# Ranking the edges of a graph kernel: places picked by a maximum and by relu sums straight from PSUM, ten columns at a time

## The chip, the cores and the metric

The kernel runs on one core of a Trainium2 chip. The metric is device time in microseconds (us) of one execution, start to end, on that core. Three runs before the change gave 7806.35, 7808.56 and 7811.46 us; the median, 7808.56 us, is the time before. A separate execution was recorded by the hardware profiler.

## The reference, cut to what matters

Two layers of a graph network run one after the other over 12,500 nodes (160 features each) and 200,000 edges. Each layer normalises the nodes, gathers a row per edge, multiplies it with weights that a small two-layer network makes from the edge's attributes, and adds the rows up by node:

```
edge_index = jnp.stack([src, dst])
h = jnp.maximum(_layernorm(x, axis=-1), 0.0)
x = x + _L0_gnn_ref(h, ..., edge_attr_4, edge_attr_10, src, dst, ...)   # gathers by src, segment_sum by dst
h = jnp.maximum(_layernorm(x, axis=-1), 0.0)
x = x + _L1_gnn_ref(h, edge_attr_3, edge_attr_64, ..., edge_index)      # gathers by dst, segment_sum by src
return x
```

`setup_inputs` sorts the edges by `dst` and leaves `src` in random order. The first layer sums by `dst`, where neighbours lie together; the second sums by `src`, and for that the kernel works out for each edge the place that it would have if the edges were sorted by the block of 128 nodes in which its `src` lies. Nothing in the reference does this sorting; it is the kernel's own means.

## The kernel before, in words

The program (`program`) is a row of stages. Each stage allocates its tiles and semaphores, runs its engines, and ends in a barrier of all engines (`Names.clear`), so no stage overlaps the next. The order is: constants, weights, an examination of `dst`, `count_edges` and `rank` for `src`, the edge records, (only if `dst` is unsorted: the same for `dst`), tables of groups, and then the two layers with a stage between them. Only constants, `count_edges` and `rank` are touched.

There are nb = 98 blocks of 128 nodes. The edges, padded, fill 128 partitions by 1570 columns. `examine_destinations` finds that `dst` is sorted, and the second pair of `count_edges` and `rank` is not run.

*`count_edges`* makes, for every class of columns and every block, the number of edges. Columns fall into 2 * RANKED = 10 classes (column modulo 10). VectorE makes one-hot codes of the low and the high part of each block number, TensorE multiplies them in 157 matmuls into one PSUM bank (L345), VectorE takes out what belongs to each class, spreads it, TensorE sums it over the partitions (L353) and VectorE copies it to `total` and reduces it to `count` (L394, L396).

*`rank`* gives each edge its place. PSUM bank v (v = 0, 1) holds for five classes of columns and 98 blocks (490 numbers a partition) the next free place of each block. They start as `base`, a running sum of `count` and `total` made by nine additions on VectorE (L502), put into PSUM by a matmul with the identity (L456). Then 314 batches of five columns follow, odd and even ones on the two banks. For batch g:

- a one-hot code `hot` of the five columns' block numbers is made, block innermost (for each column, 98 numbers in a row): three columns by GpSimd, one instruction each (L446), two by VectorE in one instruction (L515). The four `hot` buffers turn round;
- TensorE multiplies it by `before`, ones above the diagonal (L471), which adds for each edge the number of edges of its block in earlier partitions; the bank now holds in each partition the place for every block;
- VectorE multiplies the bank by `hot` into `picked` (L524), so that only the edge's own block stays, and ScalarE sums four of the five columns, one activation with an accumulator output each (L480); VectorE reduces the fifth (L528);
- TensorE multiplies `hot` by `not_before` (L462), which adds the rest of the batch, so that every partition holds the next free places.

The order on each engine is the program's. TensorE runs for batch g the advance (L462) of batch g-2 and then the matmul L471 of g; VectorE runs the pick of g, its part of the one-hot of g+2 and the small reduce of g. Semaphores: `pool_hot` and `hot_ready` (one-hot made), `ranked` (L471 done), `read` (L524 done), `advanced` (L462 done), `reduced` (L480 done). At the end VectorE adds a number for the padding edges (L545 to L547), and SyncE stores the places.

*`constants`* makes identity, ramps and triangles on GpSimd before anything else.

Of the kernel before, what the change touches and what calls it, by code (L numbers as in the profile page):

```python
# [16 lines left out]
RANKED, BY_ACT, BY_POOL = 5, 4, 3  # L17
# [87 lines left out]
def loop_blocks(eng, n, body, step=LONG_UNROLL):  # L105


    m = (n - 1) // step * step
    loop_pairs(eng, m, body, step=step)
    for b in range(m, n):  # L110
        body(b, b % step, b // step)
# [40 lines left out]
def constants(nc, C):  # L152

    ctx = ExitStack()
    with ctx:
        a = Names(nc, ctx, "const")
        done, filled = a.sem("done"), a.sem("filled")
# [3 lines left out]
        def _(pool):  # L161
            pool.memset(C["ident"][:, :], 0.0).then_inc(filled, 1)
            pool.memset(C["before"][:, :], 1.0).then_inc(filled, 1)
            pool.memset(C["not_before"][:, :], 1.0).then_inc(filled, 1)
            pool.memset(C["ones"][:, :], 1.0).then_inc(done, 1)
            pool.memset(C["ones_f32"][:, :], 1.0).then_inc(done, 1)
            pool.wait_ge(filled, 3)
# [3 lines left out]

            pool.affine_select(out=C["before"][:, :], in_=C["before"][:, :], compare_op=ALU.is_gt, fill=0.0,
                               base=0, pattern=[[1, P]], channel_multiplier=-1).then_inc(done, 1)

            pool.affine_select(out=C["not_before"][:, :], in_=C["not_before"][:, :], compare_op=ALU.is_ge, fill=0.0,
                               base=0, pattern=[[-1, P]], channel_multiplier=1).then_inc(done, 1)
            nb = C["blocks"]
            pool.iota(C["block_ramp"][:, :], [[1, nb]], base=0, channel_multiplier=0,
# [3 lines left out]
            pool.wait_ge(done, 7)  # L182


def make_hot(nc, C, hot, blk, g, nb):

    return nc.vector.tensor_tensor(hot[:, :].rearrange("p (c b) -> p c b", c=RANKED), bcast(C["block_ramp"][:, :], 1, RANKED),
                             bcast(blk[:, bass.ds(g * RANKED, RANKED)], 2, nb), ALU.is_equal)
# [108 lines left out]
def count_edges(nc, C, stage, key, cols, nb, total, count):  # L297
# [6 lines left out]
    K = 2 * RANKED  # L304
# [4 lines left out]
    with ctx:  # L309
# [6 lines left out]
        own_sums, counts = a.sb("own_sums", [K * nh, K, LO]), a.sb("counts", [K * nh, LO])  # L316
        spread = a.sb("spread", [K * nh, K, nh * LO])
        sums_ps = a.ps("sums")
        CLASSES = 4
        total_ps = [a.ps(f"total{i}") for i in range(-(-K // CLASSES))]  # L320
# [20 lines left out]
        def _(pe):  # L341
            for i in range(parts):
                pe.wait_ge(hot_ready, 2 * (i + 1))
                for g in range(*part(i)):
                    last_ = nc.tensor.matmul(sums_ps[0:K * nh, 0:K * LO],  # L345
                                             hot_high[:, g * K:(g + 1) * K, :].rearrange("p c h -> p (c h)"),
                                             hot_low[:, g * K:(g + 1) * K, :].rearrange("p c l -> p (c l)"),
                                             start=g == 0, stop=g == n - 1)
            last_.then_inc(summed, 1)
            pe.wait_ge(spread_ready, 1)  # L350
            for i in range(len(total_ps)):
                m = min(CLASSES, K - i * CLASSES)
                last_ = nc.tensor.matmul(total_ps[i][:, 0:m * nh * LO], C["ones_f32"][0:K * nh, :],  # L353
                                         spread[:, i * CLASSES:i * CLASSES + m, :].rearrange("p c b -> p (c b)"),
                                         start=True, stop=True)
            last_.then_inc(totalled, 1)

        @block.vector
        def _(dve):
# [16 lines left out]
            for i in range(parts):  # L376
# [8 lines left out]
            link(nc.vector.tensor_tensor(own_sums[:, :, :], sums_ps[0:K * nh, 0:K * LO].rearrange("p (c l) -> p c l", c=K),  # L385
                                         bcast(own_class[0:K * nh, :], 2, LO), ALU.mult))
            link(nc.vector.tensor_reduce(counts[:, :], own_sums[:, :, :].rearrange("p c l -> p l c"), AXX, ALU.add))

            nc.vector.tensor_tensor(spread[:, :, :].rearrange("p c (h l) -> p (c h) l", h=nh), bcast(counts[:, :], 1, K * nh),
                                    bcast(C["ident"][0:K * nh, 0:K * nh], 2, LO), ALU.mult).then_inc(spread_ready, 1)  # L390
            dve.wait_ge(totalled, 1)
            for i in range(len(total_ps)):
                m = min(CLASSES, K - i * CLASSES)
                link(nc.vector.tensor_copy(total[:, i * CLASSES * nb:(i * CLASSES + m) * nb].rearrange("p (c b) -> p c b", c=m),  # L394
                                           total_ps[i][:, 0:m * nh * LO].rearrange("p (c b) -> p c b", c=m)[:, :, 0:nb]))
            link(nc.vector.tensor_reduce(count[:, :], total[:, :].rearrange("p (c b) -> p b c", c=K), AXX, ALU.add))  # L396


def rank(nc, C, stage, key, cols, nb, pos_dram, total, count):
# [4 lines left out]
    n = cols // RANKED  # L404
    ctx = ExitStack()
    with ctx:
# [3 lines left out]
        blk, blk_f32 = a.sb("blk", [P, cols], BF16), a.sb("blk_f32", [P, cols])  # L410
        hot = [a.sb(f"hot{i}", [P, W], BF16) for i in range(4)]
        picked = [a.sb(f"picked{i}", [P, W]) for i in range(4)]
# [4 lines left out]
        base = a.sb("base", [P, 2 * W])  # L417
        end = a.sb("end", [P, nb])
        zeros = a.sb("zeros", [P, nb])
        ranks_ps = [a.ps(f"ranks{i}") for i in range(2)]  # L420
        loaded, ch, iota_done = a.sem("loaded"), a.sem("chain"), a.sem("iota")
        base_ready, based = a.sem("base_ready"), a.sem("based")
        hot_ready, ranked, read, advanced = a.sem("hot_ready"), a.sem("ranked"), a.sem("read"), a.sem("advanced")
# [11 lines left out]
        def _(pool):  # L435
# [13 lines left out]
            for g in range(n):  # L449
                hot_batch(g, g % UNROLL, g // UNROLL)  # L450
# [1815 lines left out]
```

## Time and profile before

| | |
|---|---|
| median of three timed runs | 7808.56 us |
| profiled execution | 7772.35 us |
| its span | 7769.5 us |
| TensorE busy | 6984.0 us (90%) |
| VectorE busy | 6191.8 us (80%) |
| ScalarE busy | 4788.5 us (62%) |
| GpSimd busy | 4207.0 us (54%) |

The profiled execution lies 36 us below the median of the timed runs. The span is the time from the first to the last record in it. The shares are means over stages that don't overlap and have different limits, so they say little of a single stage; the rows below are from the stretches that the change touches, and from others where the same kind of instruction can be seen. Two things about reading them: a busy TensorE is not TensorE at its peak, as matmuls are pipelined and their ends are modelled; and the granted clock is that of TensorE, where 0.50 is 1.2 GHz and 1.00 is 2.4 GHz.

### The profile page before, as it was taken

How to read it: one execution, taken by the hardware profiler on the slowest of the kernel's cores; microseconds unless marked ns; L12 is line 12 of the kernel's file. 1: busy time of each engine (PE TensorE's matmuls, PEld its weight loads, DVE VectorE, ACT ScalarE, POOL GpSimd, SP SyncE). 2: the span in 40 equal slices, each digit the busy share in tenths (PEclk: the TensorE clock that was granted, in tenths of full speed). 3: DMA queues.
4: the chain of work that ended last, by engine and by line, in shares of the span. 5: the costliest groups of instructions: out<-in, count | busy, mean ns of one | idle time of the engine just before them, and what ended most of it. 6: DMA issues, size and time to landing. Idle time of an engine off the chain costs nothing. (4 is left out here: it accounts for less than half of the span.)

```text
span 7769.5 us, 174997 instructions
## 1 busy us (share of the span) xinstructions
PE 6984.0 (90%) x30149; PEld 4670.5 (60%) x30149; DVE 6191.8 (80%) x17132; ACT 4788.5 (62%) x18402; POOL 4207.0 (54%) x4977
## 2 busy tenths in 40 slices
PE   3661989999999999989989999999999799999997
PEld 1000335555555555558778888888888655555556
DVE  5776868888888888854468777777777699999994
ACT  2772227777777777743345555455555499999993
POOL 3992347777777777732267777777777600000002
PEclk7555559999999999975599999999999899999999
DMA  0003223333333333563356666666565388888878
GB/s 20 0 0 114 75 66 74 76 77 80 81 82 84 86 86 89 80 80 117 105 170 189 187 187 183 184 182 183 176 181 173 87 251 252 251 253 252 257 242 273
DMA packets 1133142, 1085.69 MB, mean 140 GB/s; under 512 B 419408, under 2 KB 1040756, under 8 KB 1132364
## 3 DMA queue, kind: packets, MB, share of 16 engines
q1 hardware_dynamic: 938972, 630.56, 29.5%
q0 software_dynamic: 194096, 454.39, 19.3%
q14 instruction: 58, 0.48, 0.0%
q8 instruction: 16, 0.26, 0.0%
HBM read 724.70 MB, written 622.82 MB: 173 GB/s over the span
## 5 line engine op out<-in xcount | busy, mean ns | idle before, releaser
L2039 POOL DMA_INDIRECT rows_by_source<-route_row,route_at x1760 | 1734.7, 986 | 572.7 <-issue 531.3
L1536 POOL DMA_INDIRECT edge_gath<-x,edge_src x1760 | 1710.8, 972 | 591.9 <-issue 531.3
L2167 PE MATMUL edge_a<-edge_row,edge_hot 128*128 128x384 f32 x3904 | 1328.2, 494 | 80.8 <-ACT edge_row L2108 76.3
L2108 ACT ACTIVATE edge_row<-edge_row 128x32 f32<-128x32 f32 x5856 | 1270.7, 308 | 134.8 <-DMA edge_row<-rows_by_source 131.1
L1674 PE MATMUL edge_a<-edge_msg,edge_hot 128*128 128x384 f32 x3520 | 1262.8, 502 | 0.7 <-DVE edge_acc L1611 0.7
L2167 PEld LDWEIGHTS edge_a<-edge_row,edge_hot 128*128 128x128 f32 x3904 | 702.9, 189 | 705.6 <-issue 261.4
L1674 PEld LDWEIGHTS edge_a<-edge_msg,edge_hot 128*128 128x128 f32 x3520 | 637.3, 191 | 701.1 <-issue 350.1
L1567 ACT ACTIVATE edge_msg<-edge_ws,edge_ids 128x64 f32<-128x64 f32 x3520 | 882.7, 336 | 1.1 <-DVE edge_ws L1646 1.1
L1435 POOL DMA_DIRECT2D out<-node_out x98 | 53.0, 541 | 1513.7 <-DVE node_out L1373 1507.4
L1991 PE MATMUL route_w<-all_fc,route_hid 128*128 128x224 f32 x3520 | 744.1, 354 | 0.3
L1690 PEld LDWEIGHTS edge_w<-all_fc,edge_hid 100*128 100x128 f32 x3520 | 601.9, 191 | 152.5 <-ACT edge_hid L1575 38.3
L1690 PE MATMUL edge_w<-all_fc,edge_hid 100*128 100x192 f32 x3520 | 652.6, 328 | 29.5 <-ACT edge_hid L1575 29.5
L1991 PEld LDWEIGHTS route_w<-all_fc,route_hid 128*128 128x128 f32 x3520 | 631.9, 190 | 11.8 <-issue 11.8
L1556 ACT ACTIVATE edge_scaled<-edge_gath,edge_ids 128x160 f32<-128x160 f32 x1760 | 608.9, 418 | 0.0
L1575 ACT ACTIVATE edge_hid<-edge_h 100x512 f32<-100x512 f32 x440 | 262.8, 597 | 531.8 <-PE edge_h L1684 531.8
L1968 PE MATMUL route_n<-route_node,route_hotT 128*128 128x160 f32 x3520 | 585.4, 309 | 0.0
L1611 DVE SCALAR_TENSOR_TENSOR edge_acc<-edge_acc,all_table,edge_a 128x384 f32<-128x384 f32 x880 | 535.9, 609 | 16.6 <-PE edge_a L1674 9.3
L1862 ACT COPY route_near<-route_n 128x640 f32<-128x640 f32 x440 | 304.8, 693 | 353.0 <-PE route_n L1968 349.1
L1855 ACT ACTIVATE route_hid<-route_f 128x256 f32<-128x256 f32 x440 | 169.1, 384 | 572.8 <-PE route_f L1955 558.3
L1968 PEld LDWEIGHTS route_n<-route_node,route_hotT 128*128 128x128 f32 x3520 | 490.5, 190 | 28.5
L1684 PE MATMUL edge_h<-edge_eT,all_fc 10*100 10x512 f32 x880 | 488.4, 634 | 21.3 <-DMA edge_eT<-in_ea10T 21.3
L1826 DVE TENSOR_TENSOR route_w1x<-route_w,route_near 128x256 f32<-128x256 f32 x440 | 186.6, 424 | 397.9 <-PE route_w L1991 396.0
(272 smaller groups left out, 13447.4 us busy)
## 6 DMA issues: line engine op xcount, KB each, us to landing
edge_row<-rows_by_source SPq DMA_DIRECT2D x488, 650.0 KB
agg<-edge_acc SPq DMA_DIRECT2D x1368, 192.0 KB
route_node<-mixed SPq DMA_DIRECT2D x880, 80.0 KB
route_feat<-in_feat SPq DMA_DIRECT2D x880, 64.0 KB
node_agg<-agg SPq DMA_DIRECT2D x196, 192.0 KB
edge_gath<-x,edge_src POOLq DMA_INDIRECT x1760
rows_by_source<-route_row,route_at POOLq DMA_INDIRECT x1760
mixed<-node_mixed POOLq DMA_DIRECT2D x98, 176.0 KB
```

Source lines behind the costliest of these rows:

```text
L1536: pool.indirect_dma_start(out=gath[u % SLOTS][:, j, :], out_offset=None, in_=x1, in_offset=bass.IndirectOffsetOnAxis(ap=src[u][:, j:j + 1] ...
L1556: last_ = nc.scalar.activation(gsc[u % 2][:, j, :], gath[u % SLOTS][:, j, :], ACT.Copy, scale=ids[u][:, j, R_EA:R_EA + 1])
L1567: last_ = nc.scalar.activation(msg[u % 2][:, j, 96 * (c + 1):96 * (c + 1) + MS], ws[u % 2][:, j, :], ACT.Copy, scale=ids[u][:, j, R_EA + 1 ...
L1611: nc.vector.scalar_tensor_tensor(acc[at][:, h, :], prev, table[:, 2, bass.ds(i * 2 + h, 1)], aps[h][:, 0:AGG0], ALU.mult, ALU.add).then_in ...
L1674: last_ = nc.tensor.matmul(aps[h][:, 0:AGG0], hot[v][:, 2 * h + j, :], msg[v][:, 2 * h + j, :], start=j == 0, stop=j == 1)
L1684: nc.tensor.matmul(hps[0:H0, :], Wn["fc1_0"][0:ATTR0, :], eT[u][:, :], start=True, stop=True).then_inc(fc1, 1)
L1690: last_ = nc.tensor.matmul(wps[v][:, j * W_STRIDE:j * W_STRIDE + WN0], hid[0:H0, j * P:(j + 1) * P], Wn["fc2_0"][0:H0, :], start=True, sto ...
L1968: last_ = nc.tensor.matmul(nps[:, j * W_STRIDE:j * W_STRIDE + D], hotT[v][:, j * P:(j + 1) * P], node[u][:, j // 2, :], start=True, stop=True)
L1991: last_ = nc.tensor.matmul(wps[:, j * W_STRIDE:j * W_STRIDE + WN1], hid[v][:, (j // 2) * P:(j // 2 + 1) * P], Wn["fc2_1"][:, (j % 2) * WN1 ...
L2039: pool.indirect_dma_start(out=rows_b, out_offset=bass.IndirectOffsetOnAxis(ap=at[u][:, j:j + 1], axis=0), in_=row[u][:, j, :], in_offset=N ...
L2108: last_ = nc.scalar.activation(triple(u, YSH)[:, j, c, :], row[u][:, j, B_Y:B_Y + MV], ACT.Copy, scale=direction(u, c, c + 1)[:, j, :])
L2167: last_ = nc.tensor.matmul(aps[u][:, 0:AGG1], hot[v][:, j, :], row[u][:, j, B_W2V:WIDE], start=j == 0, stop=j == TILES - 1)
```

## The change

A step of `rank` now takes ten columns, a pair of batches, and there are n = 1570 / 10 = 157 of them. The columns fall into 20 classes, and PSUM holds two sets (v) of two banks (h), one bank for each half of five columns.

- The one-hot code is made by VectorE alone, in one instruction of 98 x 10 numbers, with the column innermost: for each block, the ten columns lie side by side. The ramp that it is compared with is stored in full, ten times over. A half of `hot` is now read by TensorE in runs of five numbers out of ten.
- The diagonal of `before` is 2^19 in place of 0, so the edge's own block is lifted above every other (places stay below 2^19). VectorE takes the maximum over the 98 blocks straight from PSUM for the first five columns; ScalarE takes the sum of relu(x - 2^19) for the other five, with the -2^19 as a bias from a [128,1] tile. Both step through PSUM by five numbers. No product with `hot` is formed, and `picked`, `reduced`, `pool_hot` and the float32 copy of the block numbers go. At the end one more instruction takes 2^19 off the maxima.
- Advancing takes two matmuls in place of one: `later` (ones below the diagonal and -2^19 on it) and `same` (the identity); -2^19 + 1 has no bf16 form.
- `count_edges` makes two sets of sums, one for odd and one for even steps, and `base` takes nineteen additions and four matmuls.
- TensorE runs for pair q, for each half: the wait for that half's read of pair q-2, its advance, and `before` for q.

```diff
-RANKED, BY_ACT, BY_POOL = 5, 4, 3
+RANKED = 5
+PAIR, CLASSED = 2 * RANKED, 4 * RANKED
+BEYOND = float(1 << 19)
...
 constants:
-            pool.memset(C["not_before"][:, :], 1.0).then_inc(filled, 1)
+            pool.memset(C["later"][:, :], 1.0).then_inc(filled, 1)
+            pool.memset(C["same"][:, :], 0.0).then_inc(filled, 1)
...
+            pool.affine_select(out=C["same"][:, :], in_=C["same"][:, :], compare_op=ALU.not_equal, fill=1.0, ...
...
+            pool.affine_select(out=C["before"][:, :], in_=C["before"][:, :], compare_op=ALU.not_equal, fill=BEYOND, ...
+            pool.affine_select(out=C["later"][:, :], in_=C["later"][:, :], compare_op=ALU.not_equal, fill=-BEYOND, ...
-            pool.iota(C["block_ramp"][:, :], [[1, nb]], base=0, channel_multiplier=0,
+            pool.iota(C["block_ramp"][:, :, :], [[1, nb], [0, PAIR]], base=0, channel_multiplier=0,
...
 count_edges:
-                    last_ = nc.tensor.matmul(sums_ps[0:K * nh, 0:K * LO],
+                    last_ = nc.tensor.matmul(sums_ps[g % 2][0:K * nh, 0:K * LO],
...
-                                             start=g == 0, stop=g == n - 1)
+                                             start=g < 2, stop=g >= n - 2)
...
+            for v in range(2):
+                pe.wait_ge(spread_ready, v + 1)
+                for i in range(len(total_ps[v])):
...
-            link(nc.vector.tensor_reduce(count[:, :], total[:, :].rearrange("p (c b) -> p b c", c=K), AXX, ALU.add))
+            link(nc.vector.tensor_reduce(count[:, :], total[:, :].rearrange("p (c b) -> p b c", c=2 * K), AXX, ALU.add))
...
 rank, GpSimd: hot_batch and its loop go
+            pool.memset(less[:, :], -BEYOND).then_inc(filled, 1)
...
 rank, TensorE:
+            def advance(q, u, k, h):
+                for weights in (C["later"], C["same"]):
+                    last_ = nc.tensor.matmul(ranks_ps[u % 2][h][:, 0:W], weights[:, :], half(hot[u], h), start=False, stop=True,
+                                             skip_group_check=True)
+                last_.then_inc(advanced, 1)
+            def rank_pair(q, u, k):
+                pe.wait_ge(hot_ready, q + 1)
+                for h in range(2):
+                    if not before(q, 2):
+                        pe.wait_ge(read[h], q - 1)
+                        advance(*shifted(q, u, k, -2), h)
+                    nc.tensor.matmul(ranks_ps[u % 2][h][:, 0:W], C["before"][:, :], half(hot[u], h), start=False, stop=True,
+                                     skip_group_check=True).then_inc(ranked[h], 1)
+            loop_blocks(pe, n, rank_pair, UNROLL)
...
 rank, ScalarE:
+            def pick(q, u, k):
+                act.wait_ge(ranked[1], q + 1)
+                ranks = ranks_ps[u % 2][1][:, 0:W].rearrange("p (b c) -> p b c", c=RANKED)
+                for c in range(RANKED):
+                    last_ = nc.scalar.activation(unread[u % 2][:, c, :], ranks[:, :, c], ACT.Relu, bias=less[:, :],
+                                                 accum_out=place[:, bass.ds(q * PAIR + RANKED + c, 1)])
+                last_.then_inc(read[1], 1)
...
 rank, VectorE:
-            nc.vector.tensor_copy(blk_f32[:, :], of_block[:, :]).then_inc(blk_ready, 1)
-            for c in range(1, 2 * RANKED):
+            for c in range(1, CLASSED):
...
+            def hot_pair(q, u, k):
+                if not before(q, UNROLL):
+                    dve.wait_ge(advanced, 2 * (q - (UNROLL - 1)))
+                nc.vector.tensor_tensor(hot[u][:, :, :], C["block_ramp"][:, :, :], bcast(blk[:, bass.ds(q * PAIR, PAIR)], 1, nb),
+                                        ALU.is_equal).then_inc(hot_ready, 1)
+            def pick(q, u, k):
+                dve.wait_ge(ranked[0], q + 1)
+                nc.vector.tensor_reduce(place[:, bass.ds(q * PAIR, RANKED)],
+                                        ranks_ps[u % 2][0][:, 0:W].rearrange("p (b c) -> p c b", c=RANKED), AXX, ALU.max)\
+                    .then_inc(read[0], 1)
+            def step(q, u, k):
+                pick(q, u, k)
+                if not (isinstance(q, int) and q >= n - 2):
+                    hot_pair(*shifted(q, u, k, 2))
...
+            by_max = place[:, :].rearrange("p (q c) -> p q c", c=PAIR)[:, :, 0:RANKED]
+            link(nc.vector.tensor_scalar(by_max, by_max, -BEYOND, 0.0, ALU.add, ALU.max))
```

## Rows read from the trace of the kernel before

**Rows 1.** Busy us (count) by stretch: PE, PEld, DVE, ACT, POOL; granted clock, DMA.
```profile
140.00:146.00 6.00, 3.60 (x11) 0.95 (x10) 5.26 (x15) 3.92 (x29) 3.42 (x7) 0.99 0.00 0
150.00:600.00 450.00, 286.53 (x574) 44.13 (x574) 316.63 (x863) 338.00 (x2297) 450.00 (x863) 0.50 0.00 0
800.00:1000.00 200.00, 197.41 (x366) 76.50 (x365) 164.90 (x671) 40.95 (x122) 65.14 (x122) 0.50 0.26 75
7600.00:7740.00 140.00, 113.36 (x863) 102.62 (x862) 77.03 (x315) 56.78 (x158) 42.24 (x79) 0.95 0.96 303
```

**Rows 2.** Groups by line, 0 to 700 us: count | busy us, mean ns | idle before.
```profile
L446 POOL TENSOR_SCALAR rank_src_hot<-all_block_ramp,rank_src_blk_f 128x98 bf16<-128x98 bf16 x942 | 491.8, 543 | 10.3 <-DVE rank_src_blk_f L497 5.8 <-PE rank_src_ranks L462 4.5
L480 ACT ACTIVATE rank_src_picked<-rank_src_picked 128x98 f32<-128x98 f32 x1256 | 340.6, 272 | 135.6 <-DVE rank_src_picked L524 135.6
L524 DVE TENSOR_TENSOR rank_src_picked<-rank_src_ranks,rank_src_hot 128x490 f32<-128x490 f32 x314 | 209.8, 668 | 143.3 <-PE rank_src_ranks L471 143.3
...
L515 DVE TENSOR_TENSOR rank_src_hot<-all_block_ramp,rank_src_blk 128x196 bf16<-128x196 bf16 x314 | 110.5, 352 | 3.5 <-PE rank_src_ranks L456 3.5
...
L436 POOL IOTA rank_src_own<- 128x1570 f32 x1 | 1.4, 1447 | 63.0 <-POOLq L90 63.0
```

**Rows 3.** Waits, 141 to 629 us: who waited for whom, total us, times, longest.
```profile
DVE rank_src_picked L524 <- PE rank_src_ranks L471: 143.3, 309, 0.6
...
PE rank_src_ranks L471 <- POOL rank_src_hot L446: 64.0, 116, 0.6
```

**Rows 4.** Timeline of TensorE in three places: start us, duration us, instruction.
```profile
300.89 0.57 PE L471 MATMUL rank_src_ranks<-rank_src_hot,all_before 128*128 128x490 bf16 x1 [0.49 <-DVE rank_src_hot L515]
301.25 0.61 PE L462 MATMUL rank_src_ranks<-rank_src_hot,all_not_before 128*128 128x490 bf16 x1
...
143.11 0.38 PE L462 MATMUL rank_src_ranks<-rank_src_hot,all_not_before 128*128 128x490 bf16 x1 [0.36 <-DVE rank_src_picked L524]
...
137.10 3.40 PE L456 MATMUL rank_src_ranks<-rank_src_base,all_ident 128*128 128x490 f32 x4 [16.96 <-DVE rank_src_base L502]
```

**Rows 5.** Groups of ScalarE by line and shape, whole span.
```profile
L1556 ACT ACTIVATE edge_scaled<-edge_gath,edge_ids 128x160 f32<-128x160 f32 x1760 | 608.9, 418 | 0.0
...
L1575 ACT ACTIVATE edge_hid<-edge_h 100x512 f32<-100x512 f32 x440 | 262.8, 597 | 531.8 <-PE edge_h L1684 531.8
...
L1213 ACT ACTIVATE node_hT<-node_h 96x256 f32<-96x256 f32 x98 | 37.3, 380 | 140.5 <-PE node_h L1274 140.5
```

**Rows 6.** Timeline of ScalarE at 301 us.
```profile
301.01 0.27 ACT L480 ACTIVATE rank_src_picked<-rank_src_picked 128x98 f32<-128x98 f32 x1
301.19 0.18 ACT L480 ACTIVATION_READ_ACCUMULATOR rank_src_picked<-rank_src_picked  x1
301.28 0.27 ACT L480 ACTIVATE rank_src_picked<-rank_src_picked 128x98 f32<-128x98 f32 x1
```

**Rows 7.** Groups of VectorE by line and shape, whole span.
```profile
L381 DVE TENSOR_TENSOR count_src_hot_low<-count_src_ramp,count_src_low 128x6400 bf16<-128x6400 bf16 x3 | 20.5, 6818 | 0.0
...
L396 DVE TENSOR_REDUCE all_count<-all_total 128x98 f32<-128x980 f32 x1 | 2.0, 1957 | 0.0
```

**Rows 8.** Timeline of the serial work around the ranking loop.
```profile
1.96 0.29 POOL L172 TENSOR_SCALAR_AFFINE_SELECT all_before<-all_before 128x128 bf16<-128x128 bf16 x1
2.21 0.29 POOL L175 TENSOR_SCALAR_AFFINE_SELECT all_not_before<-all_not_before 128x128 bf16<-128x128 bf16 x1
...
116.12 4.02 PE L353 MATMUL count_src_total<-count_src_spread,all_ones_f 70*128 70x448 f32 x6 [2.22 <-DVE count_src_spread L389]
...
132.64 4.41 DVE L502 TENSOR_TENSOR rank_src_base<-rank_src_base,all_total 128x98 f32<-128x98 f32 x9
...
140.54 0.64 DVE L515 TENSOR_TENSOR rank_src_hot<-all_block_ramp,rank_src_blk 128x196 bf16<-128x196 bf16 x2 [3.49 <-PE rank_src_ranks L456]
...
630.86 0.98 DVE L545 TENSOR_SCALAR rank_src_padding<-rank_src_blk 128x1570 f32<-128x1570 bf16 x1 [1.01 <-ACT rank_src_picked L480]
```

More of the change, by code:

```diff
@@ L409, in rank @@
         of_block = a.sb("of_block", [P, cols], I32)
-        blk, blk_f32 = a.sb("blk", [P, cols], BF16), a.sb("blk_f32", [P, cols])
-        hot = [a.sb(f"hot{i}", [P, W], BF16) for i in range(4)]
-        picked = [a.sb(f"picked{i}", [P, W]) for i in range(4)]
+        blk = a.sb("blk", [P, cols], BF16)
+        hot = [a.sb(f"hot{i}", [P, nb, PAIR], BF16) for i in range(UNROLL)]
+        unread = [a.sb(f"unread{i}", [P, RANKED, nb]) for i in range(2)]
         place = a.sb("place", [P, cols])
@@ L416, in rank, with half @@
         place_i = a.sb("place_i", [P, cols], I32)
-        base = a.sb("base", [P, 2 * W])
+        base = a.sb("base", [P, 4 * W])
         end = a.sb("end", [P, nb])
[L419 to L423, printed above, removed]
-        reduced, stored, blk_ready, pool_hot = (a.sem(s) for s in ("reduced", "stored", "blk_ready", "pool_hot"))
+        zeros, less = a.sb("zeros", [P, nb]), a.sb("less", [P, 1])
+        ranks_ps = [[a.ps(f"ranks{v}_{h}") for h in range(2)] for v in range(2)]
+        loaded, ch, iota_done, filled = a.sem("loaded"), a.sem("chain"), a.sem("iota"), a.sem("filled")
+        base_ready, based, stored, blk_ready = a.sem("base_ready"), a.sem("based"), a.sem("stored"), a.sem("blk_ready")
+        hot_ready, advanced = a.sem("hot_ready"), a.sem("advanced")
+        ranked, read = ([a.sem(f"{name}{h}") for h in range(2)] for name in ("ranked", "read"))
         block = ctx.enter_context(nc.Block())
+        def half(x, h):
+            return x[:, :, h * RANKED:(h + 1) * RANKED]
         @block.sync
@@ L455, in _ @@
             for v in range(2):
-                nc.tensor.matmul(ranks_ps[v][:, 0:W], C["ident"][:, :], base[:, v * W:(v + 1) * W], start=True, stop=True)\
-                    .then_inc(based, 1)
-            def advance(g, u, k):
-                pe.wait_ge(read, g + 1)
-                nc.tensor.matmul(ranks_ps[u % 2][:, 0:W], C["not_before"][:, :], hot[u][:, :], start=False, stop=True,
-                                 skip_group_check=True).then_inc(advanced, 1)
-            def rank_batch(g, u, k):
-                if not before(g, 2):
-                    advance(*shifted(g, u, k, -2))
-                pe.wait_ge(hot_ready, g + 1)
-                pe.wait_ge(pool_hot, g + 1)
-                nc.tensor.matmul(ranks_ps[u % 2][:, 0:W], C["before"][:, :], hot[u][:, :], start=False, stop=True,
-                                 skip_group_check=True).then_inc(ranked, 1)
@@ new lines, in rank_pair @@
+            def rank_pair(q, u, k):
+                pe.wait_ge(hot_ready, q + 1)
+                for h in range(2):
+                    if not before(q, 2):
[4 more added lines that the diff above has]
+            loop_blocks(pe, n, rank_pair, UNROLL)
```

139 lines of the change are left out of this document (55 added, 84 removed).

## The prediction

> **What bounds the kernel now.** I began with the granted clock and the busy time by stretch [rows 1]. From 150 to 600 us no bytes move, GpSimd is busy 450.0 of 450.0 us, and VectorE, ScalarE and TensorE have slack (316.6, 338.0 and 286.5 us); the clock is 0.50, the lower of TensorE's two levels. This is the ranking by source. It stands alone: every stage ends in a barrier, so what it loses or gains goes straight into the time. The stage of the destinations isn't run, as `dst` comes sorted.
>
> The groups by line [rows 2] say why GpSimd is the bound: 942 one-hot instructions of 543 ns, 491.8 us in all, which is 3 a batch for 314 batches. The waits [rows 3] agree: TensorE waits 64.0 us for GpSimd's part of the one-hot, and VectorE 143.3 us for TensorE behind it. From the first one-hot at 140.54 to the release of the closing arithmetic at 630.86 [rows 8] is 490.3 us, or 1.56 us a batch of 5 columns, 3.12 us for ten.
>
> **The change, part by part.** A step now ranks ten columns, so there are 157. I price each engine for one step; the slowest sets the pace, as hot has four buffers and PSUM two pairs of banks.
>
> *GpSimd.* Its 942 instructions go; nothing of it stays in the loop.
>
> *ScalarE* (five ACTIVATE with accumulator a step). Before, one of 98 elements lasts 272 ns [rows 2] and the next starts 0.27 us after it (301.01, 301.28), the accumulator's read beginning 0.18 us in and costing 0.09 us more [rows 6]. The new one differs twice. Its bias comes from a [128,1] tile: L1556 with such a scale lasts 418 ns for 160 elements [rows 5]; less 160 x 0.833 ns that is 285 ns, against 272 - 82 = 190 ns without: +95 ns. Its input is PSUM: L1213 is 380 - 213 = 167 ns fixed [rows 5], against 190: -23 ns. So 272 + 95 - 23 = 344 ns, and 0.34 us from one to the next: 5 x 0.34 = 1.70 us a step. Its input also steps by 5 words. L1575 reads PSUM at every second word and lasts 597 ns for 512 elements [rows 5], which is 427 + 170: no loss at that step. Bounds: 1.23 us a step (a bias costs nothing, 249 ns each; VectorE's 1.25 would then lead) to 2.11 us (82 ns more each if every element takes twice its time, the rate of the strided reduce below). I take 1.70, by L1556 and L1575, the nearest rows.
>
> *VectorE.* The multiply of 668 ns, the small reduce and the 352 ns one-hot go [rows 2]; one maximum over 490 elements from PSUM and one one-hot of 980 come. The multiply streams the same 490 elements from PSUM in 668 ns; L396, which steps by 98 words, takes 1957 ns for 980 [rows 7], so the maximum lies between 0.67 and 0.98 us. The one-hot before takes 352 ns for 196 elements, and L381 6818 ns for 6400 [rows 7], one element a cycle of 0.96 GHz with the key repeated innermost; at that pace 980 take 1.09 us with the next instruction overlapping, and at half of it 0.58. I take 0.65, as L524 is the one that reads PSUM, and 0.60, as the operand that repeated innermost is gone: 1.25 us together, between 1.2 and 2.1. Up to 1.7 the sum doesn't hang on it (rival C).
>
> The Trainium skill (VectorE: DVE Perf Modes, "The perf-mode tier table (the rule you actually need)") gives a two-input instruction on 16-bit data two elements a cycle and a reduce only one; its section on the mode 2x_1P asks for step 1 in every operand, which column-innermost gives and the old layout didn't. By it the one-hot would be the estimate of 0.58 us; no row here shows a two-input instruction at that pace.
>
> *TensorE.* Four matmuls of 490 columns for ten columns become six (before, later, same, each for two halves), all 128 x 128 in bf16. At clock 0.50 a lone one lasts 0.57 us; two that follow each other end at 301.46 and 301.86, so each streams 0.41 us [rows 4]. At the full clock one lasts 0.38 us, 0.19 less, so some 0.205. A step is 6 x 0.205 = 1.23 us at full clock and 2.45 us at half. The moving operand now comes in runs of 5 elements out of 10; no row shows one. From below that costs nothing; from above 0.82 us a matmul at half clock, as for one f32 pass over the same columns (3.40 us for four, rows 4). I take nothing.
>
> So the clock decides between 1.70 (ScalarE) and 2.45 us (TensorE). The base matmuls in front keep TensorE busy without a gap for 3.4 us, and 140 to 146 us then show 0.99 [rows 1]; it falls again with TensorE busy 3.60 of 6.00 us. In the new step at full clock TensorE would be busy (1.23 + 0.17) / 1.70 = 82%. The stretch from 7600 to 7740 us has 81% (113.36 of 140) and shows 0.95 [rows 1]. I take that: a tenth of the time at half clock. 157 / (0.9/1.70 + 0.1/2.45) = 275.3 us, 1.75 us a step; with 1.3 us for the first one-hot and matmuls, 276.6 us.
>
> *Around the loop* [rows 8]: three more selects and a memset at 0.25 and 0.14 us, and 0.7 for a ramp ten times as long (1447 ns for 1570 elements, rows 2), all ahead of the first barrier: +1.7. Counting makes two sums: six more f32 matmuls, +4.0 as 116.12 shows, and a final reduce twice L396, +1.96; the second set of VectorE work hides beside the first set of matmuls. Ten more additions for the base at 4.41 / 9 = 0.49: +4.9; one cast less: -0.9. Four more base passes at 0.41, the clock being up by then: +1.7 (3.4 without, and 6.5 if the step of 98 words halves the rate). One more instruction over 785 elements in front of L545's: +1.0. Together +14.4 us, nothing beside it; bounds 11 and 20.
>
> The waits that it adds: TensorE's h=1 block waits for ScalarE's reads, with the next step's one-hot and h=0 block queued behind; ScalarE has the next ranks already waiting then, since those matmuls began a step earlier. VectorE's one-hot waits for the advance of pair q-2, with the next maximum behind it; that costs nothing while VectorE's 1.25 us leave 0.45 free.
>
> **Sum.** 490.3 - 276.6 - 14.4 = 199.3 us. The profiled execution took 7772.35 us (span 7769.5), so 7573.0; the median of the timed runs is 7808.56, 0.47% above, and the saving is in stages with no transfers, so I carry it over: **7609 us**.
>
> **The rivals.**
> *A. TensorE stays at half clock.* For: 800 to 1000 us show TensorE busy 197.4 of 200 us at 0.50 [rows 1], so busy alone doesn't bring the clock up. Against: the loop starts at 0.99, and there waits stand between short f32 passes, here streams of 490 columns. 157 x 2.45 + 1.3 = 386.0; 490.3 - 386.0 - 16.0 = 88.3, and 7720 us.
> *B. Reads of PSUM at 5 words' step cost twice per element.* ScalarE 5 x 0.422 = 2.11 us a step, VectorE 0.98 + 1.09 = 2.07, close behind. For: L396's 2.0 ns an element. Against: L1575; L396 reads SBUF. 157 x 2.11 + 1.3 = 332.6; saving 490.3 - 332.6 - 14.4 = 143.3, and 7665 us. The Trainium skill (Advanced Engine Details and Errata, "PSUM Cachelines") asks that every two consecutive elements be adjacent, and this change reads none that are; L1575 breaks the same rule and shows no loss on ScalarE.
> *C. The one-hot's layout brings nothing.* At 1.09 us VectorE needs 1.09 + 0.60 = 1.69, level with ScalarE: up to 0.1 us a step by collision, 7609 to 7625. It can't be told by the time, only by the duration.
> *D. Slower: runs of 5 elements halve TensorE's rate, at the half clock.* 0.82 us a matmul, 4.9 a step: 157 x 4.9 + 1.3 = 770.6; +280.3 + 16.0, and 8105 us. For: nothing but that no row shows it. Against: TensorE would then stream without a gap, which brought the clock up at 140 us. It decides from (490.3 - 1.3 - 16.0) / 157 / 6 = 0.50 us a matmul.
>
> **How the numbers follow.** Forecast (with C) 62%, its own range 7595 to 7632; A 15%; B 14%; D 5%; 4% for a bias that costs less than a scale (1.3 to 1.6 us a step: 7540 to 7594). 0.2% is 16 us, about what timing this kernel can tell from nothing. Only D is slower, and 1% goes to clock trouble near the old time on either side: faster 0.93, same 0.02, slower 0.05. The range 7575 to 7720 leaves out D, what lies past A and half of the last 4%.
>
> **What would show it.** Right: a ranking of 270 to 285 us; ScalarE busy almost throughout, 0.34 us from one ACTIVATE to the next; maxima near 0.67 us, one-hots near 0.65; clock over 0.9. Wrong: clock 0.50 with TensorE gapless (A); ACTIVATE over 0.40 us (B); one-hots over 1.1 us (C); matmuls more than 0.5 us apart (D). A ranking above 330 us, or GpSimd found busy in it, would overturn the argument.

## The result, and the profile after

| | before | after |
|---|---|---|
| median of timed runs | 7807.79 us (4 runs, 7806.35 to 7811.46) | 7561.93 us (4 runs, 7555.81 to 7567.79) |
| ratio | | 0.9684, 95% interval 0.9668 to 0.9701 |
| profiled execution (span) | 7772.35 (7769.5) us | 7564.20 (7562.6) us |
| mean granted clock | 0.895 | 0.919 |

The change takes 245.9 us off the median, where 199.3 were forecast, and ends 13 us below the range given. The sign, the new bound and the loop's form came out as forecast; two sizes did not.

The windows of the changed kernel (columns as in [rows 1]: busy time of TensorE, its weight loads, VectorE, ScalarE, GpSimd, then granted clock, DMA share, GB/s):

```profile
157.00:164.00 7.00, 6.24 (x16) 1.84 (x16) 3.81 (x6) 6.27 (x38) 0.00 (x0) 0.51 0.01 2
164.00:400.00 236.00, 236.00 (x878) 72.86 (x877) 185.43 (x292) 235.65 (x1460) 0.00 (x0) 1.00 0.00 0
```

GpSimd, busy all the time before [rows 1], is idle; ScalarE is busy 235.65 of 236.00 us. The clock is at half speed from 157 to 164 us and at 1.00 from there to the end. TensorE shows 236.00 busy, but its ends are modelled; its starts, below, say more. Groups of the ranking by line (busy us, mean ns | idle before):

```profile
L490 ACT ACTIVATE rank_src_unread<-rank_src_ranks,rank_src_less 128x98 f32<-128x98 f32 x785 | 254.0, 685 | 1.1 <-PE rank_src_ranks L477 1.1
...
L523 DVE TENSOR_TENSOR rank_src_hot<-all_block_ramp,rank_src_blk 128x980 bf16<-128x980 bf16 x157 | 105.1, 670 | 8.7 <-PE rank_src_ranks L461 7.5 <-PE rank_src_ranks L467 1.1
L529 DVE TENSOR_REDUCE rank_src_place<-rank_src_ranks 128x490 f32 (+1 forms) x157 | 105.1, 669 | 55.2 <-PE rank_src_ranks L477 55.2
```

The 785 activations cover 254.0 us, 0.324 us each and 1.618 us a step; ScalarE waits 1.1 us in the whole loop. (A mean of 685 ns for one only says that its record stays open while the next already runs.) VectorE waits 55.2 us for TensorE. The timeline of ScalarE at the start of the loop, and of TensorE within it:

```profile
157.33 0.34 ACT L490 ACTIVATE rank_src_unread<-rank_src_ranks,rank_src_less 128x98 f32<-128x98 f32 x1
157.57 0.19 ACT L490 ACTIVATION_READ_ACCUMULATOR rank_src_unread<-rank_src_ranks,rank_src_less 128x1 f32 x1
157.66 0.33 ACT L490 ACTIVATE rank_src_unread<-rank_src_ranks,rank_src_less 128x98 f32<-128x98 f32 x1
...
270.66 0.42 PE L467 MATMUL rank_src_ranks<-rank_src_hot,all_same 128*128 128x490 bf16 x1
270.92 0.42 PE L477 MATMUL rank_src_ranks<-rank_src_hot,all_before 128*128 128x490 bf16 x1
271.18 0.42 PE L467 MATMUL rank_src_ranks<-rank_src_hot,all_later 128*128 128x490 bf16 x1
...
271.69 0.42 PE L477 MATMUL rank_src_ranks<-rank_src_hot,all_before 128*128 128x490 bf16 x1
```

One activation lasts 0.34 us, but the next starts after 0.33, before it has ended. The matmuls start 0.257 us apart at full clock (270.66 to 271.69 is four), not 0.205: six are 1.54 us of a step of 1.62, so TensorE is close behind ScalarE. The serial work that answers to [rows 8], same view:

```profile
3.56 3.23 POOL L190 IOTA all_block_ramp<- 128x980 bf16 x1
...
121.21 6.14 PE L361 MATMUL count_src_total<-count_src_spread,all_ones_f 70*128 70x448 f32 x12 [2.22 <-DVE count_src_spread L398]
...
141.43 5.58 DVE L511 TENSOR_TENSOR rank_src_base<-rank_src_base,all_total 128x98 f32<-128x98 f32 x19
147.07 7.43 PE L461 MATMUL rank_src_ranks<-rank_src_base,all_ident 128*128 128x490 f32 x8 [19.72 <-DVE rank_src_base L511]
154.53 1.25 DVE L523 TENSOR_TENSOR rank_src_hot<-all_block_ramp,rank_src_blk 128x980 bf16<-128x980 bf16 x2 [7.52 <-PE rank_src_ranks L461]
...
156.03 1.28 ACT L490 ACT_TABLE_LOAD   x1 [156.03 <-PE rank_src_ranks L477]
...
412.84 0.57 DVE L547 TENSOR_SCALAR rank_src_place<-rank_src_place 128x785 f32<-128x785 f32 x1 [2.51 <-ACT rank_src_unread L490]
```

The loop runs from 154.53 to 412.84: 258.3 us for 490.3 [rows 8].

**The stages behind it.** From the first and last start on a stage's main tile, in us, with a second profile of either kernel (the first two runs below):

| stretch | before | before, again | after | after, again |
|---|---|---|---|---|
| start to the edge records | 643.1 | 643.7 | 426.1 | 427.1 |
| records to the first layer's edges | 480.4 | 481.1 | 481.8 | 479.5 |
| first layer's edges | 2290.7 | 2293.0 | 2300.9 | 2290.5 |
| second layer, rows made and scattered | 2251.4 | 2249.5 | 2230.7 | 2233.1 |
| second layer, rows summed | 1373.9 | 1382.3 | 1385.6 | 1390.1 |

Two lines move by more than they differ from run to run: the ranking, by 217 us, and the scattering stage, of which the change touches no line, by 16 to 21 us. The others differ by up to 10 to 16 us within the four profiles; the cause of that stays open.

### The profile page after: what moved, and what is told of

The parts are those of the page before. It is cut to its first block and busy times, and to the rows that moved or that the text cites. A ratio compares the mean times of both kernels' runs of the same rounds, so it can differ in the third digit from the quotient of the medians.

```text
span 7562.6 us, 170982 instructions
## 1 busy us (share of the span) xinstructions
PE 6960.2 (92%) x30467; PEld 4725.5 (62%) x30467; DVE 6056.8 (80%) x16520; ACT 4675.0 (62%) x17460; POOL 3696.0 (49%) x4040
## 5 line engine op out<-in xcount | busy, mean ns | idle before, releaser
L2042 POOL DMA_INDIRECT rows_by_source<-route_row,route_at x1760 | 1712.2, 973 | 573.3 <-issue 518.4
L1687 PE MATMUL edge_h<-edge_eT,all_fc 10*100 10x512 f32 x880 | 490.3, 637 | 21.1 <-DMA edge_eT<-in_ea10T 21.1
```

The source lines that it names most:

```text
L1687: nc.tensor.matmul(hps[0:H0, :], Wn["fc1_0"][0:ATTR0, :], eT[u][:, :], start=True, stop=True).then_inc(fc1, 1)
L2042: pool.indirect_dma_start(out=rows_b, out_offset=bass.IndirectOffsetOnAxis(ap=at[u][:, j:j + 1], axis=0), in_=row[u][:, j, :], in_offset=N ...
```

## The experiments

**1 and 2. Both kernels again, on one chip.**

> The kernel before, unchanged, profiled anew beside its own timing. Its first profiled execution took 7772.35 us, its timed runs 7806 to 7811 us. Theory 1 (the 36 us lie in stages with transfers, that move from one occasion to the next): a new profile shows the ranking between the same marks (490.3 us from first one-hot to release of the closing arithmetic, within 1 us), and a total that differs from 7772 by 20 us or more, in the two layers. Rival (the timed runs run the ranking slower, e.g. by a GpSimd that takes longer): the ranking of the new profile is 20 us or more off 490.3.

> The changed kernel, unchanged, on the same chip as the others of this call. Theory 1: ranking 258.3 us from the first one-hot to the closing arithmetic, within 1 us, as in its first profile, and about 245 us under the kernel before in the timed runs, of which 217 us lie ahead of the edge records and the rest in the layers. Rival (the change saves some 245 us by itself): the marks ahead of the edge records are 245 us apart.

Before: 7801.45 us (10 runs), beside 7793.19 (13 runs of the same kernel in that comparison), ratio 1.0009 [1.0000, 1.0019]. After: 7563.24 us (7557.38 to 7564.97), ratio 0.9705 [0.9688, 0.9721]. Over all comparisons here, 46 timed executions of the kernel before lie between 7783.6 and 7811.46 us (median 7794.8). The profile of 7772.35 us, on which the sum stood, lies 11 us below all of them; the eight runs of the kernel after lie within 12 us. The new profiles have the loop at 490.2 and 258.5 us, as expected, so both rivals fall: the ranking is no slower in a run of 7786.91 us, and the marks ahead of the edge records are 217 us apart, not 245. That run is 15 us off the first profile, and not the 20 that I had set; where the 36 us of the timed runs lie, it doesn't settle.

**3. The layout undone: block innermost.**

```diff
-        hot = [a.sb(f"hot{i}", [P, nb, PAIR], BF16) for i in range(UNROLL)]
+        hot = [a.sb(f"hot{i}", [P, PAIR, nb], BF16) for i in range(UNROLL)]
```

(and ramp, base, ranks and their readers likewise)

> The changed kernel with the one part undone that changes the layout: one-hot, ranks in PSUM and start values with the block innermost again, so the maximum and the relu sums read PSUM without a step, and the one-hot repeats the key innermost. Theory (ScalarE sets the pace at 1.62 us a step, the step of 5 words costs it nothing, and the layout pays only on VectorE, whose one-hot goes from 0.67 to about 1.17 us): activations start 0.32 us apart as now, VectorE needs 1.1 + 0.6 = 1.7 us a step and takes over, ranking 265 to 280 us, total 5 to 20 us longer than the changed kernel; the f32 passes for the start values go from 0.89 to about 0.41 us apiece at the full clock. Rival B of the prediction (a step through PSUM costs per element): activations become shorter, 0.24 to 0.28 us apart, the maximum under 0.6 us, and the ranking is no longer than 258 us.

7560.98 us (7560.00 to 7565.77), ratio 0.9701 [0.9684, 0.9717]: no difference from the changed kernel, where 5 to 20 us more were expected. Its group of the one-hot, and its timelines of VectorE and of ScalarE:

```profile
L523 DVE TENSOR_TENSOR rank_src_hot<-all_block_ramp,rank_src_blk 128x980 bf16<-128x980 bf16 x157 | 183.6, 1170 | 6.5 <-PE rank_src_ranks L461 6.3
```
```profile
268.87 0.66 DVE L529 TENSOR_REDUCE rank_src_place<-rank_src_ranks 128x490 f32 x1
269.45 1.17 DVE L523 TENSOR_TENSOR rank_src_hot<-all_block_ramp,rank_src_blk 128x980 bf16<-128x980 bf16 x1
270.54 0.66 DVE L529 TENSOR_REDUCE rank_src_place<-rank_src_ranks 128x490 f32 x1
...
268.92 0.36 ACT L490 ACTIVATE rank_src_unread<-rank_src_ranks,rank_src_less 128x98 f32<-128x98 f32 x1
...
269.24 0.37 ACT L490 ACTIVATE rank_src_unread<-rank_src_ranks,rank_src_less 128x98 f32<-128x98 f32 x1
```

The layout does what it says, 670 ns instead of 1170, yet VectorE's step of 1.67 us (268.87 to 270.54) is hardly longer than ScalarE's 1.62. The loop lasts 265.0 us (150.60 to 415.55), 6.6 more than in the changed kernel and the least that I had expected; most of that the start gets back: the short ramp takes 0.23 us instead of 3.23 and the base matmuls 6.22 instead of 7.43, and the first one-hot starts at 150.60 instead of 154.53. The records start at 428.8, against 426.1 and 427.1. The base passes take 0.78 us each here, not the 0.41 that I expected, since from 145 to 148 us the clock is still 0.50. Rival B falls: reading neighbours, the activations still start 0.32 us apart and the maximum takes 0.66 us, against 0.67 at a step of 5 words.

**4. One part alone: two of five columns on GpSimd in the kernel before.**

```diff
-RANKED, BY_ACT, BY_POOL = 5, 4, 3
+RANKED, BY_ACT, BY_POOL = 5, 4, 2
```

> The kernel before with GpSimd making two of the five columns of a one-hot in place of three, VectorE the other three; nothing else. Theory (GpSimd's three instructions of 0.52 us set 1.56 us a batch): GpSimd's part falls to 1.04 us; the batch is then set by VectorE's 0.58 + 0.37 + 0.17 = 1.1 us and ScalarE's 4 x 0.27 = 1.07 us with the wait between, 1.15 to 1.35 us, ranking 360 to 425 us, total 65 to 130 us shorter than before. Rival (TensorE at half clock sets the batch with the waits before it): less than 30 us shorter.

7666.32 us (7664.46 to 7669.16), ratio 0.9837 [0.9821, 0.9854]; the records start 125 to 126 us earlier. ScalarE now has hardly any pause (waits for VectorE 16.5 us in all, 135.6 in [rows 2]): its four copies start 0.28 us apart, 1.11 us in most batches and 1.16 on the mean, against 1.56. VectorE and GpSimd have hardly any pause either (busy 244.84 and 250.00 of 250.00 us, 200 to 450), so which of the three sets the batch now isn't shown. More than half of the gain was to be had by one digit, and GpSimd was the bound before, as read.

**5. No offset (the bias) on ScalarE.** The 2^19 is taken off the start values instead.

```diff
-            link(nc.vector.tensor_tensor(base[:, 0:nb], end[:, :], count[:, :], ALU.subtract))
+            link(nc.vector.scalar_tensor_tensor(base[:, 0:nb], end[:, :], -BEYOND, count[:, :], ALU.add, ALU.subtract))
...
-                    last_ = nc.scalar.activation(unread[u % 2][:, c, :], ranks[:, :, c], ACT.Relu, bias=less[:, :],
+                    last_ = nc.scalar.activation(unread[u % 2][:, c, :], ranks[:, :, c], ACT.Relu,
```

> The changed kernel without the offset operand on ScalarE: the 2^19 is taken off the start values instead, and the relu runs with no offset. My theory: ScalarE sets the step of the ranking (its activations start 0.324 us apart, five a step, 1.62 us), and the copies of the kernel before, which have no offset, started 0.28 us apart in the run with two GpSimd columns; if the offset operand makes the difference, ScalarE needs 5 x 0.28 = 1.40 us and TensorE, whose six products start 0.255 us apart, sets the step with 1.53 us: the loop lasts 240 us instead of 258, and the time falls by about 14 to 18 us to about 7546. Rival: reading the ranks from PSUM is what makes 0.32 of 0.28; then the spacing stays 0.32 and the time within 4 us of the changed kernel. A second rival, ScalarE doesn't set the step: spacing falls, time stays.

7534.97 us (7528.87 to 7543.48), ratio 0.9669 [0.9653, 0.9686]. The records start at 411.6, 15 us earlier, as forecast for a step set by TensorE; the rest of the 28 us lies in the later stages, which the edit doesn't touch, so the total misses the 14 to 18 us that were forecast. ScalarE's group, and the timelines of ScalarE and TensorE:

```profile
L487 ACT ACTIVATE rank_src_unread<-rank_src_ranks 128x98 f32<-128x98 f32 x785 | 185.8, 256 | 62.5 <-PE rank_src_ranks L476 62.5
```
```profile
270.82 0.24 ACT L487 ACTIVATE rank_src_unread<-rank_src_ranks 128x98 f32<-128x98 f32 x1
...
271.05 0.25 ACT L487 ACTIVATE rank_src_unread<-rank_src_ranks 128x98 f32<-128x98 f32 x1
...
270.53 0.42 PE L466 MATMUL rank_src_ranks<-rank_src_hot,all_same 128*128 128x490 bf16 x1
270.79 0.42 PE L476 MATMUL rank_src_ranks<-rank_src_hot,all_before 128*128 128x490 bf16 x1
```

The spacing falls from 0.324 to 0.23 us, further than the 0.28 that I expected, and ScalarE now waits 62.5 us for TensorE's last matmul of a half. The loop lasts 243.1 us, some 1.54 us a step, which is TensorE's six matmuls at 0.257. ScalarE did set the step, and the offset was 0.09 us of it; both rivals fall.

**6. The one-hot half by half**, each half 98 blocks by 5 columns, column innermost.

```diff
-        hot = [a.sb(f"hot{i}", [P, nb, PAIR], BF16) for i in range(UNROLL)]
+        hot = [a.sb(f"hot{i}", [P, 2, nb, RANKED], BF16) for i in range(UNROLL)]
...
-            return x[:, :, h * RANKED:(h + 1) * RANKED]
+            return x[:, h, :, :]
```

> The changed kernel with the one-hot stored half by half, each half 98 blocks by 5 columns with the column innermost, so that a product reads 490 neighbouring elements instead of 98 runs of 5 out of 10. Theory: the runs of 5 out of 10 are what keeps the products 0.255 us apart instead of 0.205; they go to 0.205, the one-hot stays near 0.67 us (its innermost stretch is a run of columns as before), and since ScalarE sets the step the time moves by under 5 us (the shorter ramp on GpSimd alone gives 1.6). Rival: innermost runs of 5 cost VectorE its rate, the one-hot goes to 1.17 us as with the block innermost, VectorE then sets the step with 1.67 us, and the loop is 4 to 8 us longer. Second rival: the products stay 0.255 us apart, the layout of the one-hot is not their cause.

7551.49 us (7543.45 to 7567.23), ratio 0.9694 [0.9674, 0.9713], which overlaps the changed kernel's; the records start at 424.2. TensorE's timeline:

```profile
269.95 0.37 PE L467 MATMUL rank_src_ranks<-rank_src_hot,all_same 128*128 128x490 bf16 x1
270.16 0.37 PE L477 MATMUL rank_src_ranks<-rank_src_hot,all_before 128*128 128x490 bf16 x1
```

The matmuls are 0.21 us apart when their 490 elements are neighbours. Runs of 5 out of 10 cost a fifth of the rate; the one-hot, whose innermost runs are now 5 long and not 10, takes 0.1 us more (772 ns). Neither moves the time beyond its spread while ScalarE sets the step. Both rivals fall.

**7. Both edits.**

> Both edits at once: no offset operand on ScalarE and the one-hot half by half. If ScalarE's spacing falls to 0.28 us without the offset and the products go to 0.205 us, ScalarE still sets the step, at 5 x 0.28 = 1.40 us, with TensorE at 1.23 and VectorE at about 1.25 under it: loop 220 us, about 36 us under the changed kernel, 7526. If only one of the two happens, the step stays at 1.53 (TensorE, 7545) or 1.62 us (ScalarE, 7562).

7497.18 us (7493.88 to 7502.35), ratio 0.9618 [0.9602, 0.9634]: faster than the changed kernel by about 65 us, and the version to keep. 36 us less were expected. The records start at 367.7, and the loop lasts 200.6 us, against 220 expected. Waits of ScalarE and VectorE, by group:

```profile
L487 ACT ACTIVATE rank_src_unread<-rank_src_ranks 128x98 f32<-128x98 f32 x785 | 185.0, 259 | 27.3 <-PE rank_src_ranks L476 23.2
L520 DVE TENSOR_TENSOR rank_src_hot<-all_block_ramp,rank_src_blk 128x980 bf16<-128x980 bf16 x157 | 118.6, 756 | 7.7 <-PE rank_src_ranks L460 7.5
...
L527 DVE TENSOR_REDUCE rank_src_place<-rank_src_ranks 128x490 f32 (+1 forms) x157 | 102.9, 655 | 1.2 <-PE rank_src_ranks L476 1.1
```
```profile
269.85 0.66 DVE L527 TENSOR_REDUCE rank_src_place<-rank_src_ranks 128x490 f32 x1
270.43 0.76 DVE L520 TENSOR_TENSOR rank_src_hot<-all_block_ramp,rank_src_blk 128x980 bf16<-128x980 bf16 x1
271.11 0.66 DVE L527 TENSOR_REDUCE rank_src_place<-rank_src_ranks 128x490 f32 x1
```

I had expected ScalarE at 1.40 us; it needs 5 x 0.23 = 1.15, TensorE 6 x 0.21 = 1.26, and VectorE, which waits for nothing in the loop to speak of, 1.26 (269.85 to 271.11). The three are nearly level, and VectorE, the one without a wait, sets the step.

**8 to 11. Why an untouched stage is some 19 us shorter.** In it GpSimd issues 1760 scatters in a row, four a step, each some 0.30 us after the end of the one ahead of it. The instructions of that line (min/median/max ns, first and last start) in the kernel before, again, and in the changed kernel:

```profile
L2039 POOL DMA_INDIRECT rows_by_source<-route_row,route_at x1760: 983/984/1022, 3926.5 to 6194.1; - x196
```
```profile
L2042 POOL DMA_INDIRECT rows_by_source<-route_row,route_at x1760: 972/972/1008, 3716.9 to 5964.7; - x196
```

From start to start that is 1.289 us on the mean (3926.5 to 6194.1 in 1759 steps) against 1.278: eleven ns x 1760 = 19.4 us. Four kernels look for the cause. *8. Before, with 256 unused bytes of SBUF where the changed kernel has its third table:*

```diff
-             "not_before": a.sb("not_before", [P, P], BF16), "ones": ...
+             "not_before": a.sb("not_before", [P, P], BF16), "pad": a.sb("pad", [P, P], BF16), "ones": ...
```

> The kernel before with 256 bytes per partition of unused SBUF beside the weight tables, where the changed kernel has its third table; nothing else. In the changed kernel the 1760 scatters of GpSimd in the fourth stage took 972 ns each instead of 983 and the stage was 19 us shorter, though none of its lines changed. Theory one: where the tiles lie in SBUF makes this; then the scatters take 972 ns here and the time is 19 us under the kernel before. Theory two: it is the rest of GpSimd's program (its 942 selections are gone) or chance; then they take 983 ns and the time is that of the kernel before within 10 us.

7790.65 us (10 runs), ratio 0.9996 [0.9986, 1.0006]; scatters 983/984/1022 ns. This shift of addresses isn't it.

*9. Before, with GpSimd's selections taken out (and TensorE's wait for them) and all five columns on VectorE:*

```diff
-                for c in range(BY_POOL):
-                    last_ = nc.gpsimd.tensor_scalar(hot[u][:, c * nb:(c + 1) * nb], C["block_ramp"][:, :], ...
...
-RANKED, BY_ACT, BY_POOL = 5, 4, 3
+RANKED, BY_ACT, BY_POOL = 5, 4, 0
```

> The kernel before with all five columns of a batch's one-hot written by VectorE and none by GpSimd, whose 942 selections go. For the ranking: VectorE then has 0.67 (product) + about 0.65 (one-hot of 490, from 0.45 for 294 and 0.35 for 196) + 0.25 (last sum) less some 0.1 of overlap at each, about 1.3 us a batch, more than ScalarE's 4 x 0.28 = 1.12; the 314 batches take about 410 us, not 490, so some 75 to 90 us are saved, less than the 125 us of the run with two columns. For the fourth stage: if GpSimd's selections earlier in the program are why its scatters took 983 ns and not 972, they take 972 here and the stage lasts 2232 us; if they have no part in it, 983 ns and 2250 us.

7699.21 us (2 runs), ratio 0.9885 [0.9852, 0.9918]. The records start at 567.4, 76 us earlier, as expected: VectorE sets 1.32 us a batch. The scatters take 973/976/1011 ns and the stage 2234.5 us, so it is short without the selections.

*10. After, with 942 fills by GpSimd during the ranking:*

```diff
+            for g in range(2 * n):
+                if g >= UNROLL:
+                    pool.wait_ge(spared, g - UNROLL + 1)
+                for c in range(3):
+                    last_ = pool.memset(spare[g % UNROLL][:, c * nb:(c + 1) * nb], 0.0)
+                last_.then_inc(spared, 1)
```

> The changed kernel with 942 fills of 98 elements by GpSimd into spare tiles during the ranking (output unaffected): as many instructions on GpSimd as the kernel before had there, of another kind. If the number of GpSimd's instructions ahead of the fourth stage makes its scatters 983 ns instead of 972, they take 983 here and the stage 2250 us, 19 us more than in the changed kernel; if it is the kind of the instructions, or neither, 972 ns and 2232 us. In the ranking I expect at most a few us more, unless GpSimd's fills and VectorE get in each other's way: ScalarE sets the step and VectorE has 0.35 us of 1.62 free.

7549.60 us (2 runs), ratio 0.9693 [0.9665, 0.9721]; the records start at 426.2. Scatters 972/972/1010 ns: the number of GpSimd's instructions isn't it.

*11. After, with 400 selections of the old kind, into spare tiles:*

```diff
+            for g in range(400):
+                if g >= UNROLL:
+                    pool.wait_ge(spared, g - UNROLL + 1)
+                nc.gpsimd.tensor_scalar(spare[g % UNROLL][:, :], C["ones"][:, 0:nb], less[:, 0:1], None, ALU.is_equal).then_inc(spared, 1)
```

> The changed kernel with 400 selections of 98 elements by GpSimd into spare tiles during the ranking (output unaffected), the instruction that the kernel before ran there 942 times; 400 x 0.54 = 216 us lie beside the 258 us of the loop. If that kind of instruction ahead of the fourth stage is why its scatters took 983 ns instead of 972, they take 983 here and the stage is 19 us longer than in the changed kernel; if it was something else in the kernel before (where its program lay, or where its selections stood), they stay at 972 and the stage at 2232 us. In the ranking ScalarE sets the step, so I expect the loop to stay within 5 us.

7577.58 us (2 runs), ratio 0.9722 [0.9694, 0.9751]; the records start at 425.8, as in the changed kernel. Its scatters:

```profile
L2049 POOL DMA_INDIRECT rows_by_source<-route_row,route_at x1760: 983/984/1022, 3712.7 to 5980.3; - x196
```

A median of 984 again, and the stage is back at 2249.5 us. So the runs point to the `tensor_scalar` instructions that GpSimd runs in the ranking: with them each of its scatters, 3 ms later, takes some 11 ns longer, and 400 do it as well as 942. All thirteen profiles fall in line, and the edits go in both directions. One rival is left: 9 and 10 ran on another chip than 1 to 8, and 11 on a third, and neither of these two chips has a profile of the other length beside it. On the first chip alone the lengths part by the kernel (984 or 985 in three profiles, 972 to 974 in five). By what means the selections do it isn't shown: it can be what they leave in GpSimd or merely that the program contains them, and the gathers of the first layer have a median of 946 or 947 ns in the kernel before, in the changed one and in this one alike.

## Why the prediction was right or wrong

- *GpSimd the bound.* Right: experiments 4 and 9 gain 125 and 76 us by moving its work alone.
- *ScalarE sets the new step; 1.70 us, with a tenth of the time at half clock 1.75: 276.6 us for the loop.* The engine was right and the size wrong; this is the first step that failed. Measured 258.3. Of the 18.3 us, 12.9 are the spacing (157 x 1.618 = 254.0, not 266.9): the forecast had the next activation start when one ends, as the copies before did [rows 6], and the 344 ns were right for its length (0.34 us), but here the next starts 0.09 us after the accumulator's read does, at 0.324. 8.4 are the clock: I took it from a stretch at 0.95 with TensorE busy 81% [rows 1], and that was no likeness. Here it is 1.00 from 164 us on. The busy share alone doesn't tell: in the loops of experiment 6 (first row) and 9 (second) TensorE is busy alike, and the clocks are 1.00 and 0.50. The rest of the loop took 4.3 us where I put 1.3 (-3.0): its two ends, with ScalarE's table load of 1.28 us now behind the first ranks, and 1.1 us of waits.

```profile
200.00:360.00 160.00, 139.54 (x593) 49.45 (x594) 142.09 (x198) 160.00 (x991) 0.00 (x0) 1.00 0.00 0
...
200.00:450.00 250.00, 221.54 (x382) 39.76 (x381) 250.00 (x572) 223.86 (x1522) 0.00 (x0) 0.50 0.00 0
```

- *A bias costs 95 ns.* Right: 0.324 - 0.23 = 0.09 us. The Trainium skill (ScalarE: Activation LUTs, "What ACT_TABLE_LOAD costs") has each operand of [128,1] add some 93 ns; the two kernels without offset agree.
- *VectorE 0.65 + 0.60.* Right in the sum: 669 and 670 ns, the one-hot starting before the maximum has ended; of 1.62 us a step it waits 0.35 (55.2 / 157), so it needs 1.27, where 1.25 were forecast.
- *Steps through PSUM cost nothing.* Right (rival B falls): the maximum at every fifth word takes 669 ns, and 0.66 us over neighbours (experiment 3); ScalarE's activations start 0.32 us apart in both. "PSUM Cachelines" of the Trainium skill (Advanced Engine Details and Errata) asks for every two consecutive elements to be adjacent for best throughput; for these two readers the runs show no gain from it.
- *Runs of 5 cost TensorE nothing.* Wrong without effect: 0.257 instead of 0.205 us, far from the 0.50 from which D decides, and covered by ScalarE. It decides as soon as ScalarE is relieved (experiments 5 and 7).
- *The layout of the one-hot.* C falls: its effect was real (670 against 1170 ns, and 6.6 us of the loop in experiment 3). That the time doesn't show it, as C had said, holds.
- *+14.4 us around the loop.* Measured +15.0, by errors that cancel. Constants +4.1 for +1.7: the ramp of 980 bf16 took 3.23 us, and I had priced it by a ramp of float32. Count +5.0 for +6.0. Additions +1.2 for +4.9: 19 take 0.29 us each, 9 took 0.49. Those nine had run beside GpSimd's first selections; in experiment 9, without these, they take 2.63 us in all instead of 4.41 (row below). Base matmuls +4.0 for +1.7: of the 2.3 us too little, 1.2 are the reading of float32 at a step of 98 words (7.43 us, and 6.22 as neighbours in experiment 3); the other 1.1 are there among neighbours too, where the clock was still 0.50 from 145 to 148 us and not up, as I had taken it. The cast -0.9 as forecast, with 0.6 more of a wait for the edges' keys in front of it; the tail +1.0 as forecast.

```profile
133.11 2.63 DVE L490 TENSOR_TENSOR rank_src_base<-rank_src_base,all_total 128x98 f32<-128x98 f32 x9
```

- *"The saving is in stages with no transfers, so I carry it over."* The second step that failed. It assumed that nothing outside moves; GpSimd's scatters in the second layer became some 11 ns shorter, 19.4 us. In the sum of profiles this was masked by luck: 7573.0 forecast, 7564.20 measured, since the profile before was an uncommonly short execution.

In sum: 199.3 forecast + 18.3 (loop) - 0.6 (around it) + 19.4 (scatters) = 236.4 us. The 46 executions before, at a median of 7794.8, less 7561.93 to 7563.24 make 232 to 233. The first four, at 7807.79, stand 13 us above that median; this scatter between comparisons covers the rest of the 245.9, and its cause stays open.

## What to carry to other kernels

Price an engine's stream by the distance from start to start, not by the length of an instruction, and price each operand's layout for every engine that reads it: here the best layout was neither the old nor the new one but one that gave TensorE neighbours and VectorE short runs. A price read while another engine ran beside need not hold once that engine's work is gone. Where an engine's work is removed altogether, look at what else that engine does, even milliseconds later. And take a saving off several executions of the kernel before, not off the one that has a trace.

## What the runs showed of the hardware

- GpSimd's indirect scatter: 984 or 985 ns (median) in the five kernels whose GpSimd also ran `tensor_scalar` on 98 elements (before, its repeat, 4, 8 and 11), 972 to 976 in the eight without.
- TensorE, 490 bf16 columns at full clock: 0.205 to 0.21 us when they are neighbours, 0.257 in runs of 5 out of 10.
- ScalarE, 98 elements with an accumulator output, start to start: 0.23 us from PSUM with no offset, 0.27 to 0.28 for the in-place copies in SBUF, 0.324 from PSUM with an offset tile.
- VectorE's one-hot of 980 bf16: 670 ns with the column innermost, 772 in runs of 5, 1170 with the key repeated innermost; 723 (mean) while GpSimd runs its selections beside it (experiment 11).
- VectorE's nine additions of 98 float32 in a row: 4.41 us beside GpSimd's selections, 2.63 without them (experiment 9).
